# Horizontal scans and a depthwise convolution in one stage, four images apart

### Which function is being tuned?

```python
def _dir_scan(xT, w_seq):                      # layer 1
    def step(prev, xs):
        xr, wr = xs
        new = jnp.maximum(wr * prev + xr, 0.0)
        return (new, new)
    _, outs = jax.lax.scan(step, xT[0], (xT[1:], w_seq))
    return jnp.concatenate([xT[:1], outs], axis=0)
# lc, rc: scans along W from the left and the right; uc, dc: scans along H
ctx = jnp.concatenate([lc, rc, uc, dc], axis=1)
out = jnp.maximum(jnp.einsum('bkhw,ck->bchw', ctx, conv_w) + conv_b, 0.0)

pooled = x.mean(axis=(2, 3))                   # layer 2
hdn = jax.nn.relu(pooled @ w1 + b1)
kernels = (hdn @ w2 + b2).reshape(b, NK, 3, 3) # a 3x3 kernel for each image and channel
out = depthwise_conv(x, kernels)               # padding 1

gate = sigmoid((max2x2 + mean2x2) * mlp_w + 2.0 * mlp_b)   # layer 3
fs = conv1x1(concat([x * gate, x]), conv_w) + conv_b
att = conv7x7(concat([max over c of fs, mean over c of fs]), convout_w) + convout_b
return sigmoid(att) * fs
```

### What was edited?

The horizontal stage is rewritten and takes the depthwise work of the four images before with it. It runs four times, each for four images, in 32 steps: chunk k of image 0, 1, 2, 3, then chunk k+1. A step is 8 rows of each quarter, 128 partitions by 2048 elements, so a scan is of 2048 elements. The data lie in the order quarter times channel in the loads; S and M are mixed on 16 sub-tiles, and a turn by identity matmuls, on 16 sub-tiles too, brings the rectified result to the layout of the store. In the second, third and fourth run each step also convolves one depthwise tile of the preceding four images; its tile and its PSUM bank group have one buffer. Statistics and kernels are made after each run, for four images, and a plain depthwise stage does the last four images. The scan gates are loaded again every four steps. The stores go out from GpSimd. In the last stage x3 lies in y itself, natural layout, and the result is added to it in HBM by an accumulating DMA; the residual's load and VectorE's add are gone.

```diff
+GI = 4
+RC = 8
+CE = RC * W
+NK = QR // RC
+STEPS = GI * NK
+RD = 8
+SLOTS = 2
+ND = QR // RD
+PITCH = 264
+COL = 4
+TAPS = 9
+EARLY = 2
+def scan_depthwise_phase(nc, top, tag, b0, x1, pb, gates, io, norm, x2, mv2, dw):
...
+        gt = sb("gate", [P, 2, 2, Q, 512])
+        x_in, xn = sb("x_in", [P, 4, Q, 512]), sb("xn", [P, 2, CE])
+        pb_in = sb("pb_in", [P, Q * Q, 2 * QR])
+        S, M = sb("S", [P, 2, CE]), sb("M", [P, 2, CE])
+        y, seen = sb("y", [P, Q, 512]), sb("seen", [P, CE])
...
+            tile, out = sb("tile", [P, RD + 2, PITCH]), sb("out", [P, 2, Q, 512])
...
+        rows = lambda v, at, b, k, j: bass.AP(v.tensor, at + b * (C * HW) + (k * RC + 2 * j) * W, [[HW, C], [QR * W, Q], [1, 512]])
...
+                def load_x(n):
+                    if n >= 4:
+                        sp.wait_ge(x2_out[n % 4], 64 * (n // 4))
+                        sp.wait_ge(counted, n - 3)
+                    for j in range(Q):
+                        sp.dma_start(x_in[C * j:C * j + C, n % 4, :, :], rows(x1, 0, image(n), chunk(n), j)).then_inc(x_full[n % 4], 16)
+                def load_pb(n):
+                    if n >= 1:
+                        sp.wait_ge(fwd_mixed, n)
+                    for j in range(Q):
+                        sp.dma_start(pb_in[C * j:C * j + C, :, :],
+                                     bass.AP(pb.tensor, image(n) * (C * HW) + (chunk(n) * RC + 2 * j) * QR,
+                                             [[HW, C], [QR * QR, Q * Q], [1, 2 * QR]])).then_inc(pb_full, 16)
+                def load_rows(n):
+                    b, k = dw["b0"] + n // ND, n % ND
+                    if n >= 1:
+                        sp.wait_ge(conved, n)
+                    for q in range(Q):
+                        r0 = 1 if (q, k) == (0, 0) else 0
+                        r1 = RD + 1 if (q, k) == (Q - 1, ND - 1) else RD + 2
+                        src = bass.AP(x2.tensor, (b * C * HW) + W + (q * QR + k * RD + r0 - 1) * W, [[HW, C], [W, r1 - r0], [1, W]])
+                        sp.dma_start(tile[C * q:C * q + C, r0:r1, COL:COL + W], src).then_inc(d_full, 16)
...
+                for n in range(STEPS):
+                    if n + 2 < STEPS:
+                        load_x(n + 2)
+                    if n % GI == 0 and n // GI + 1 < NK:
+                        load_gates(n // GI + 1)
+                    if dw is not None and n + 1 < STEPS:
+                        load_rows(n + 1)
+                    if n + 1 < STEPS:
+                        load_pb(n + 1)
+            @block.gpsimd
+            def _(pool):
+                def store_x2(n):
+                    pool.wait_ge(added, n + 1)
+                    for j in range(Q):
+                        pool.dma_start(rows(x2, W, image(n), chunk(n), j), x_in[C * j:C * j + C, n % 4, :, :]).then_inc(x2_out[n % 4], 16)
...
+                def count(n):
+                    i, k = n % GI, chunk(n)
+                    act.wait_ge(added, n + 1)
+                    if n >= 1:
+                        act.wait_ge(counted, n)
+                    act.activation(seen[:, :], flat(x_in[:, n % 4, :, :]), ACT.Identity, bias=neg[:, i:i + 1],
+                                   accum_out=sums[:, i, 0, k:k + 1]).then_inc(summed, 1)
+                    act.wait_ge(summed, n + 1)
+                    act.activation(seen[:, :], flat(x_in[:, n % 4, :, :]), ACT.Square, bias=neg[:, i:i + 1],
+                                   accum_out=sums[:, i, 1, k:k + 1]).then_inc(counted, 1)
+                def unload(n):
+                    e, k = n // ND, n % ND
+                    act.wait_ge(conved, n + 1)
+                    if n >= 2:
+                        act.wait_ge(o_out[n % 2], 64 * (n // 2))
+                    act.activation(flat(out[:, n % 2, :, :]), flat(ps_d[:, :, :]), ACT.Identity, bias=dw["shift"][:, e:e + 1],
+                                   accum_out=sums_d[:, e, 0, k:k + 1]).then_inc(evac, 1)
+                    act.wait_ge(evac, n + 1)
+                    act.activation(flat(ps_d[:, :, :]), flat(ps_d[:, :, :]), ACT.Square, bias=dw["shift_near"][:, e:e + 1],
+                                   accum_out=sums_d[:, e, 1, k:k + 1]).then_inc(d_counted, 1)
...
+                for n in range(STEPS):
+                    if n >= 1:
+                        rectify(n - 1)
+                    if 1 <= n and n + 1 < STEPS:
+                        normalise(n + 1)
+                    if dw is not None:
+                        unload(n)
+                    if n >= 1:
+                        count(n - 1)
...
+                def scans(n, d):
+                    at = 8 * n + 4 * d
+                    g, xs = flat(gt[:, chunk(n) % 2, d, :, :]), xn[:, n % 2, :]
+                    if n >= 1:
+                        dve.wait_ge(bwd_mixed if d else fwd_mixed, n)
+                    dve.tensor_tensor_scan(order(S[:, d, :], d), order(g, d), order(xs, d), 0.0, ALU.mult, ALU.add).then_inc(step, 1)
+                    dve.wait_ge(step, at + 1)
+                    dve.memset(first(S[:, d, :], d), 0.0).then_inc(step, 1)
+                    dve.wait_ge(step, at + 2)
+                    dve.tensor_tensor_scan(order(M[:, d, :], d), order(g, d), order(S[:, d, :], d), 0.0, ALU.mult, ALU.min).then_inc(step, 1)
+                    dve.wait_ge(step, at + 3)
+                    dve.tensor_copy(first(S[:, d, :], d), first(xs, d)).then_inc(step, 1)
+                def add(n):
+                    dve.wait_ge(back, n + 1)
+                    xs = flat(x_in[:, n % 4, :, :])
+                    dve.tensor_tensor(xs, xs, flat(ps[:, :, :]), ALU.add).then_inc(added, 1)
...
+                    scans(n, 0)
+                    if n >= 1:
+                        add(n - 1)
+                    scans(n, 1)
...
+                def mix(w, src, start, stop):
+                    for g in range(Q):
+                        for j in range(Q):
+                            last = nc.tensor.matmul(ps[C * g:C * g + C, j, :], w[C * j:C * j + C, :], src[C * j:C * j + C, 512 * g:512 * g + 512],
+                                                    start=start, stop=stop, tile_position=(C * j, C * g))
+                    return last
+                def forward(n, start):
+                    wait_alone(pe, pb_full, 64 * n + 64, passed)
+                    if not start:
+                        wait_alone(pe, added, n, passed)
+                    for g in range(Q):
+                        for j in range(Q):
+                            nc.tensor.matmul(ps[C * g:C * g + C, j, :].rearrange("p (r q l) -> p r q l", q=Q, l=QR), eye[C * j:C * j + C, :],
+                                             pb_in[C * j:C * j + C, Q * g:Q * g + Q, :].rearrange("p q (r l) -> p r q l", l=QR),
+                                             start=True, stop=False, tile_position=(C * j, C * g))
+                    wait_alone(pe, step, 8 * n + 4, passed)
+                    mix(w_pos[:, 0, :], S[:, 0, :], False, False)
+                    mix(w_neg[:, 0, :], M[:, 0, :], False, False).then_inc(fwd_mixed, 1)
+                def backward(n):
+                    wait_alone(pe, step, 8 * n + 8, passed)
+                    mix(w_pos[:, 1, :], S[:, 1, :], False, False)
+                    mix(w_neg[:, 1, :], M[:, 1, :], False, True).then_inc(bwd_mixed, 1)
+                def turn(n):
+                    wait_alone(pe, rectified, n + 1, passed)
+                    for j in range(Q):
+                        for g in range(Q):
+                            last = nc.tensor.matmul(ps[C * j:C * j + C, g, :], eye[C * g:C * g + C, :], y[C * g:C * g + C, j, :],
+                                                    start=True, stop=True, tile_position=(C * g, C * j))
+                    last.then_inc(back, 1)
+                def taps(n, t0, t1, start):
+                    if t0 == 0:
+                        wait_alone(pe, d_full, 64 * n + 64, passed)
+                        wait_alone(pe, prepared, n + 1, passed)
+                        if not start:
+                            wait_alone(pe, d_counted, n, passed)
+                    for tap in range(t0, t1):
+                        dy, dx = tap // 3, tap % 3
+                        for j in range(Q):
+                            for q in range(Q):
+                                row = 2 * j + dy
+                                last = nc.tensor.matmul(ps_d[C * j:C * j + C, q, :].rearrange("p (r w) -> p r w", w=W), diag[C * q:C * q + C, tap, :],
+                                                        tile[C * q:C * q + C, row:row + 2, COL - 1 + dx:COL - 1 + dx + W],
+                                                        start=(tap == 0), stop=(tap == TAPS - 1), tile_position=(C * q, C * j))
+                    if t1 == TAPS:
+                        last.then_inc(conved, 1)
+                if dw is not None:
+                    taps(0, 0, TAPS, True)
+                forward(0, True)
+                with pe.Fori(1, STEPS) as n:
```

(173 more changed lines are left out.)

178 lines of the change are left out of this document (95 added, 83 removed).

### What does the profiler show before the change?

One profiled execution on the slowest core, in us unless ns is written; L12 is line 12 of the kernel. 1 busy time (PEld: TensorE's weight loads), 2 busy tenths in 40 slices (PEclk: granted clock), 3 DMA queues, 4 the chain that ended last, 5 costly groups with the idle time before them and its releaser, 6 DMA issues. The chain is left out here.

```text
span 10428.5 us, 231394 instructions
## 1 busy us (share of the span) xinstructions
PE 8597.5 (82%) x94534; PEld 4317.5 (41%) x94534; DVE 8119.3 (78%) x8233; ACT 3960.2 (38%) x3404; POOL 392.1 (4%) x661
## 2 busy tenths in 40 slices
PE   8788858888888886888888888799996788888787
PEld 4453323333333332333333333366664344444443
DVE  7557759999999997999999999622223677777774
ACT  4310004444444443444444444322222455455452
POOL 0001110000000000000000000000000011111111
PEclk9889979999999998999999999999998899889998
DMA  9779987778888875444444444499996688888888
GB/s 325 239 213 352 349 240 204 224 214 225 232 223 212 233 209 199 153 153 152 151 151 153 152 154 151 138 242 241 241 242 169 154 207 209 205 205 206 204 212 182
DMA packets 1685247, 2170.22 MB, mean 208 GB/s; under 512 B 703444, under 2 KB 1326231, under 8 KB 1659415
## 3 DMA queue, kind: packets, MB, share of 16 engines
q1 hardware_dynamic: 1463574, 1617.72, 60.9%
q0 software_dynamic: 77568, 277.40, 7.6%
q10 hardware_dynamic: 143872, 272.68, 7.2%
HBM read 1473.85 MB, written 693.64 MB: 208 GB/s over the span
## 5 line engine op out<-in xcount | busy, mean ns | idle before, releaser
L699 PE MATMUL ve_ps<-ve_S,held_w_dir 128*128 128x512 f32 x2048 | 1145.2, 643 | 494.0 <-DVE ve_S L685 489.8
L1189 PE MATMUL dw_ps<-dw_tile,dw_diag 32*32 32x512 f32 x36864 | 1220.5, 598 | 44.7 <-DVE dw_tile L1136 21.7
L674 DVE TENSOR_TENSOR_SCAN ve_S<-ve_gate,ve_xn 128x1024 f32<-128x1024 f32 x512 | 1145.4, 2279 | 74.2 <-DMA ve_gate<-gates 46.5
L674 DVE TENSOR_TENSOR_SCAN ho_S<-ho_gate,ho_xn 128x1024 f32<-128x1024 f32 x512 | 1143.7, 2275 | 69.5 <-ACT ho_xn L919 46.6
L680 DVE TENSOR_TENSOR_SCAN ho_M<-ho_gate,ho_S 128x1024 f32<-128x1024 f32 x512 | 1145.3, 2279 | 0.7
L680 DVE TENSOR_TENSOR_SCAN ve_M<-ve_gate,ve_S 128x1024 f32<-128x1024 f32 x512 | 1145.3, 2279 | 0.0
L700 PE MATMUL ve_ps<-ve_M,held_w_neg 128*128 128x512 f32 x2048 | 1114.1, 627 | 0.0
L1452 PE MATMUL ga_ps<-ga_rows,ga_w_att 32*32 32x512 f32 x28672 | 1019.7, 615 | 74.2 <-DMA ga_rows<-maps 39.5
L699 PE MATMUL ho_ps<-ho_S,held_w_dir 128*128 128x512 f32 x2048 | 1050.0, 594 | 0.0
L700 PE MATMUL ho_ps<-ho_M,held_w_neg 128*128 128x512 f32 x2048 | 1048.0, 593 | 0.0
L1189 PEld LDWEIGHTS dw_ps<-dw_tile,dw_diag 32*32 32x32 f32 x36864 | 830.3, 103 | 434.0 <-issue 181.4
(11 more groups left out here) (174 smaller groups left out, 10179.3 us busy)
## 6 DMA issues: line engine op xcount, KB each, us to landing
ve_gate<-gates SPq DMA_DIRECT2D x518, 512.0 KB, 5.3
dw_tile<-x SPq DMA_DIRECT2D x480, 320.0 KB, 6.0
sp_xin<-x SPq DMA_DIRECT2D x128, 1024.0 KB
iv_xin<-x SPq DMA_DIRECT2D x128, 1024.0 KB, 15.5
x<-iv_xin POOLq DMA_DIRECT2D x128, 1024.0 KB, 9.4
ve_img<-x SPq DMA_DIRECT2D x64, 2048.0 KB
pb<-ve_img SPq DMA_DIRECT2D x64, 2048.0 KB
ho_x_in<-x SPq DMA_DIRECT2D x256, 512.0 KB, 5.2
```

The lines of the kernel that those rows point to most:

```text
L674: dve.tensor_tensor_scan(flat(S[:, d, :], r), flat(gate[d], r), flat(xn, r), 0.0, ALU.mult, ALU.add).then_inc(step, 1)
L699: nc.tensor.matmul(out, w_pos[:, first + d, :], S[:, d, e], start=(d == 0 and extra is None), stop=False)
L1189: last = nc.tensor.matmul(ps[C * j:C * j + C, u, q, :].rearrange("p (r w) -> p r w", w=W), diag[C * q:C * q + C, tap, :], tile[C * q:C * q ...
```

### How fast was the old version?

| what | value |
|---|---|
| time, median of 3 (lowest, highest) | 10431.33 us (10427.42, 10443.35) |
| profiled execution: its own time, span | 10430.13 us, 10428.5 us |
| busy share PE, DVE, ACT, POOL | 82%, 78%, 38%, 4% |
| PE MATMUL of the depthwise taps, L1189, 32x512, x36864 | busy 1220.5 us |
| PE MATMUL of the attention taps, L1452, 32x512, x28672 | busy 1019.7 us |
| ACT evacuation of a depthwise tile, L1210, 128x2048, x128 | 1968 ns each |
| horizontal stage, depthwise stage, last stage | about 4000 to 6675, 6720 to 7975, 8000 to 10428 us |

### What happened to the run time?

New time over old: 0.933, so faster.

The changed kernel takes 9731.23 us (median of 4, 9720.09 to 9738.7) against 10429.38 us measured beside it: 698 us less, a ratio of 0.933 with a 95% interval of 0.931 to 0.934.

A forecast was written before the change was run, and what follows sets the result against it. DMA traffic was taken to bound the fused step (24.5 us), TensorE and DMA to stay in the last stage. Minus 300 us for the fused part and minus 250 for the last stage gave 9880 us, range 9500 to 10,250.

The forecast's parts named there:

- what limits the two old stages: Old horizontal stage bound by VectorE (248.66 of 250 us), depthwise stage using TensorE for 244 of 250 us.
- VectorE's step: New fused stage: four scans of 2048 at 4.4 us each, with the add and serial waits 21 us per step.
- the sum of the fused part: Horizontal plus depthwise work: 670, 2350, 315 and 365 us, giving 3700 instead of 4000, minus 300.
- the term for fills, drains and pauses: New stage: four fills, drains and slow stretches at TensorE's lower clock add 365 us.
- the 4000 assumed: Old horizontal and depthwise stages: together they take about 4000 us.
- the three terms: Fused part: 670 us for the first 32 steps, 2350 for the other 96, 315 for the last four images' depthwise work.
- TensorE's work in a fused step: Fused step: fifteen rounds of sixteen sub-tiles on TensorE, near 16 us at the old rate.
- what sets the fused step: Fused step: DMA traffic decides, 22 to 27.5 us per step, taken as 24.5.
- Its rates: Fused step's DMA traffic: 2.8 us per MB for 2 KB packets, 5.0 for 1 KB rows.
- the gates' bytes: Fused step's DMA sum: counted with x1, x2 and the result, 3.7 MB together costing 10.3 us.
- the last stage: VectorE's residual wait and add go, TensorE's 204 of 250 us stays; tile 17.9 to about 16 us, minus 250.
- The way to the other side: 512-byte packets and contention make steps 31 us, accumulating DMA cancels last-stage gain: about 10,760 us; chance of slower 0.08.

### Why the prediction held, and which steps did not

The forecast was 9880 us, 550 below before; the time fell by 698, to 9731 us, inside the range of 9500 to 10,250.

**The main cause.** Of the 698 us, the larger part comes from running scans, which fill VectorE, beside depthwise taps, which fill TensorE. With only that overlap taken away the changed kernel took 10,301.0 us, 570 more. The second part is the accumulating store: with the residual's load and add put back alone it took 10,027.0 us, 296 more. Together that is 866. If the two simply add, the rest of the change costs 168 us, and the traces show where. With the overlap taken away, the stages between the vertical and the last one took 149 us more than before, and with the residual put back the last stage, now on the natural layout of x3, took 26 us more than before. The steps without depthwise work are no part of that cost: 20.5 us for 2048 elements against 20.8 for two old chunks, VectorE busy 246 of 250 us. The pauses are the larger part of it: the stage is entered and left four times instead of once, with 67 to 71 us from the last scan of a run to the first of the next. In 47 to 58 of them TensorE is busy for 16 us or less, at a granted clock of 0.50 to 0.53, all but wholly at its lower level of 1.2 GHz.

**Right: what limits the two old stages, and VectorE's step.** The prediction held that VectorE limits the horizontal stage and TensorE the depthwise one, so that they fit side by side. For the new step it estimated 4.4 us for a scan of 2048 and 21 us in all; measured were 4.42 and 20.8.

**Right in size: the sum of the fused part.** 670, 2350 and 315 us were forecast for the first run, the other three and the last depthwise work; 666, 2335 and 318 were measured. Mis-sized was the term for fills, drains and pauses: 365 us forecast, but the measured 3586 less those three leaves 267. That error of 98 us, with 27 us by which the old stages took longer than the 4000 assumed and 16 us on the three terms, is why this part gave 441 and not 300. TensorE's work in a fused step was put near 16 us at the old rate and came to 17.8 (570 / 32), at a granted clock near 0.90 instead of 1.00; nothing hung on it.

**Wrong: what sets the fused step.** The prediction held that DMA traffic decides, with 22 to 27.5 us per step from the rates of the old depthwise stage, and took 24.5. The measured 24.3 us is near that, by another mechanism, so the match is luck. The depthwise tile has one buffer, so the rows of the next tile are asked for only after the last tap of this one: on average 11.6 us until they are there, and 11.5 us of taps with the turn of the scan result between them. With the rows loaded by the same DMAs into a buffer that nothing reads, every byte still moved, a step took 22.2 us and the kernel 9527.5. So the traffic fits in 22.2 us at most, and the upper part of the forecast range is too high. Its rates were no fixed prices: the queue of the loads took 4.9 us of all 16 DMA engines' time per MB in the changed kernel (80.6% of 250 us for 40.77 MB) and 4.4 for the same loads with the rows aside (80.3% for 46.10 MB). Traffic isn't innocent, as it makes the rows late. Every fourth step the gates are loaded ahead of them in the same queue; there the rows take 17 us instead of about 10, and the step 29.4 to 29.9 us instead of 21 to 22.4. The prediction had the gates' bytes in its sum, but spread evenly over the steps. That the gates are the cause is read from the trace; no run took them away. With pb, the vertical part that each step adds, loaded in 8 KB pieces instead of 512 bytes (the same amount, but not the elements that belong there), the kernel took 9631.1 us, 100 less.

**Half right: the last stage.** A gain of 250 us was forecast and 278 seen in the traces, from 17.9 us for a tile (14 in 250 us) to 15.5 (about 16). But both VectorE's wait for the residual and its add were named as what goes, and TensorE's work was held to stay. With a second multiply of the add's length on VectorE, the kernel took 9730.9 us, as without. So the gain is that of the residual's load. The trace points to the wait for it and not to its traffic, which is argued and not shown by a run: VectorE, in order, stood some 4 us per tile before the residual, and with it the maxima and the gate that TensorE needs next. Without it TensorE is busy 220 of 250 us instead of 204, and its granted clock rises from 0.89 to 0.97; over the whole stage its busy time falls from 1904 to 1786 us.

**The way to the other side**, a step of 31 us and an accumulation as dear as what it replaces, did not come. The accumulating store does take more DMA time for a byte (below), but the residual's load goes with it.

### What carries over to other kernels?

Two stages that fill different engines are worth putting side by side even where that means more barriers; the price of the extra pauses, some 70 us without a scan each here, belongs in the sum. When the fused step then matches neither engine's work, follow one buffer around: last use, issue, landing, next use. Look at single steps and not only at their mean: here three of four took 21 to 22.4 us and the fourth, with a large load ahead in the same queue, almost 30. A DMA share near 1 can be the effect of waiting as well as its cause, and only a run that keeps the bytes and drops the wait tells.

### What did the runs show that was not expected?

A full DMA share does not mean a fixed rate. At a share of 1.07 the stretch of scans and taps together moved 255 GB/s, and with the rows of the depthwise tile loaded into a buffer that nothing reads, at 1.08, it moved 281; the depthwise stage of before moved 241 at 0.98.

An accumulating store costs more DMA time than a plain one. The queue of the stores in 8500 to 8750 us, a stretch of the last stage in both kernels, first before (plain store), then after:

```profile
q0 software_dynamic: 4480, 14.68, 17.7%
```

```profile
q0 software_dynamic: 9321, 16.96, 45.8%
```

That is 1.2% of the engines' time for a MB against 2.7%, with 1.8 times the packets for a MB. On GpSimd the 512 issues are busy 449 us instead of 270. The Trainium skill ("DMA: Bandwidth & Descriptors", section "SWDGE vs HWDGE vs iDMA") ties accumulation to DMAs issued from GpSimd; all that accumulate here are, and no run tried another engine.

A loop body of two fused steps on TensorE, with a second buffer for the tile, cost 4.1 us a step (392 / 96) against a body of one, with the same matmuls in the same order. The kernel took 10,123.6 us. The longer loop's instructions were fetched again in each round, 9.3 packets a round, and TensorE stood 193 us of 650 for nothing else that the profile shows; the loop of one step had no such packet in the same 650 us.
